# A graph network step: edge lists from the input, one reciprocal, gathered degrees, three looked-up source columns

### What is the reference?

```python
def layer0(x, src, dst):                       # N = 100000 nodes, D = 64, E = 25000 edges, dst sorted
    deg = ones(N).at[src].add(1)
    dinv = rsqrt(deg)
    y = segment_sum((dinv[src] * dinv[dst])[:, None] * x[src], dst, N)
    return y + (dinv * dinv)[:, None] * x
def layer1(x, e, src, dst):                    # e: (E, 32)
    h = gelu(concat([x[src], x[dst], e], 1) @ W_m1 + b_m1)
    boxes = segment_sum(gelu(h @ W_m2 + b_m2), dst, N)
    c = gelu(concat([x, boxes], 1) @ W_c1 + b_c1)
    return x + gelu(c @ W_c2 + b_c2)
x = layernorm(x + layer0(x, src, dst))
x = layernorm(x + layer1(x, edge_attr, src, dst))
```

### Which lines change?

The edge window and the sources are read from the input into their rows and patched at the edges, and no longer from a padded copy; the copies stay, in rows of 125 numbers. The early histogram tiles move behind the index work. The table of degrees takes the place of that of their inverse roots; the square root, one reciprocal and a Newton step go, and a gathered degree has its root taken with those looked up. Three source columns of four are looked up and one is gathered (before, two and two), the gathers of degrees are issued among those of rows, and the lookup's banks are handed out by half chunks, three in turn. In the dense passes the last layer's outputs go to banks 2 and 3 and no longer to the transposes' banks. The diff, cut:

```diff
-LS = 2
+LS = 3
...
-EARLY = 2
+GLEAD = 10
...
+        ps_o2 = ps[:, 2:4, :]
         ps_w = ps[0:D, 0, :]
         ps_ag = ps[:, 3, 0:EF]
-        look_bank = lambda s, t: (5, 6, 4, 7, 2, 1)[3 * s + t // 2]
-        ps_look = [[ps[:, look_bank(s, t), (t % 2) * LC:(t % 2 + 1) * LC] for t in range(TPC + LS)] for s in range(2)]
+        look_banks = ((5, 6), (4, 7), (2, 1))
+        ps_look = [[ps[:, pair[t // 2], (t % 2) * LC:(t % 2 + 1) * LC] for t in range(TPC)] for pair in look_banks]
...
+        def look_units(c):
+
+            first = units(c.back(1)) if c.n > -AHEAD else 0
+            targets, sources = (c.n, lcol, range(TPC)), (c.n + AHEAD, scol, range(TPC, TPC + LS))
+            return list(enumerate([unit for unit in (targets, sources) if 0 <= unit[0] < CH], first))
...
+            edge = RE * (ROWS - 1)
+            sp.dma_start(rwin[1:ROWS - 2, :], bass.AP(dst.tensor, RE - 1, [[RE, ROWS - 3], [1, RE + 2]])).then_inc(s_win, 16)
+            sp.wait_ge(s_edge, 3)
+            sp.dma_start(rwin[ROWS - 2:ROWS - 1, :],
+                         dst[edge - RE - 1:edge + 1].rearrange("(q e) -> q e", q=1)).then_inc(s_win, 16)
+            sp.dma_start(rwin[ROWS - 1:ROWS, 0:E - edge + 1],
+                         dst[edge - 1:E].rearrange("(q e) -> q e", q=1)).then_inc(s_win, 16)
+            sp.dma_start(rwin[0:1, 1:RE + 2], dst[0:RE + 1].rearrange("(q e) -> q e", q=1)).then_inc(s_win, 16)
+
             sp.wait_ge(s_guard, 3)
+            rows_of = lambda a: a.rearrange("(a b) c -> a (b c)", a=200)
+            flat = lambda a: a.rearrange("(a b) -> a b", a=200)
+            sp.dma_start(rows_of(dsts[1:E + 1, :]), flat(dst)).then_inc(s_dst, 16)
             sp.dma_start(dsts[E + 1:EP + 1, :], sort_s[0:EP - E, :]).then_inc(s_dst, 16)
             sp.dma_start(dsts[0:1, :], sort_i[0:1, 0:1]).then_inc(s_dst, 16)
             sp.dma_start(dsts[EP + 1:EP + 2, :], sort_i[0:1, 1:2]).then_inc(s_dst, 16)
-
-            full = E // RE
-            sp.wait_ge(s_hfill, 1)
-            sp.dma_start(rsrc[0:full, :], src[0:full * RE].rearrange("(q e) -> q e", e=RE)).then_inc(s_hsrc, 16)
...
+            act.wait_ge(s_edge, 4)
+            act.dma_start(rsorted[0:full, :], src[0:full * RE].rearrange("(q e) -> q e", e=RE)).then_inc(s_rows, 16)
+            act.dma_start(rsorted[full:full + 1, 0:E - full * RE],
+                          src[full * RE:E].rearrange("(q e) -> q e", q=1)).then_inc(s_rows, 16)
...
-            act.activation(zT[:, 1, 0:CH * J], deg[:, :], ACT.Sqrt).then_inc(s_root, 1)
-            act.wait_ge(s_dinv, 1)
-            act.dma_start(dinv_t.rearrange("(c p j) a -> p c (j a)", p=P, j=J),
-                          dinv[:, :].rearrange("p (c j) -> p c j", j=J)).then_inc(s_dt, 16)
+            act.dma_start(deg_t.rearrange("(c p j) a -> p c (j a)", p=P, j=J),
+                          deg[:, :].rearrange("p (c j) -> p c j", j=J)).then_inc(s_dt, 16)
...
-                    act.activation(zT[:, n.two, :], ps_xT.rearrange("p a b -> p (a b)"), ACT.Gelu,
+                    act.activation(zT[:, n.two, :], ps_o2.rearrange("p a b -> p (a b)"), ACT.Gelu,
...
-                    pe.wait_ge(d_og, n.n)
+                    pe.wait_ge(d_Ts, 2 * n.n)
...
-                    if q >= 2 or n.n >= 1:
+                    if q >= 2:
                         pe.wait_ge(d_cg, 4 * n.n + q - 1)
+                    elif n.n >= 1:
+                        pe.wait_ge(d_og, n.n)
...
-                    pe.wait_ge(d_cg, 4 * n.n + q + 1)
-                    mm = pe.matmul(ps[half * D:(half + 1) * D, i, :], wc2[0:HC, :],
+                    pe.wait_ge(d_cg, 4 * n.n + i + 3)
+                    mm = pe.matmul(ps_o2[half * D:(half + 1) * D, i, :], wc2[0:HC, :],
...
-                        pe.wait_ge(q_sel, b.n + AHEAD - 1)
-                    look(b, range(0 if b.real() else TPC, TPC + LS if b.back(-AHEAD).real() else TPC)).then_inc(q_look, 1)
+                    for unit, (_, _, tiles) in look_units(b):
+                        if unit >= 3:
+                            pe.wait_ge(q_sel, unit - 2)
+                        look(b, unit, tiles).then_inc(q_look, 1)
...
-            root = zT[:, 1, 0:CH * J]
             dve.wait_ge(s_hist, TILES)
-            dve.tensor_scalar(deg[:, :].rearrange("p (a b) -> p a b", a=2), hist, 1.0, None, ALU.add).then_inc(s_deg, 1)
-            dve.wait_ge(s_root, 1)
-            then(dve.reciprocal(dinv[:, :], root), s_deg, 2)
-            newton(dinv[:, :], deg[:, :], root, s_deg, 2)
-            dve.sem_inc(s_dinv, 1)
-
             a1, r1 = zT[:, 0, 0:CH * J], zT[:, 1, 0:CH * J]
-            then(dve.tensor_tensor(a1, dinv[:, :], dinv[:, :], ALU.mult), s_scale, 1)
-            then(dve.tensor_scalar(a1, a1, 1.0, None, ALU.add), s_scale, 2)
-            then(dve.tensor_tensor(a1, a1, a1, ALU.mult), s_scale, 3)
-            then(dve.reciprocal(r1, a1), s_scale, 4)
-            then(dve.tensor_scalar(eps_a[:, :], r1, EPS, None, ALU.mult), s_scale, 5)
+            by_bank = lambda a: a.rearrange("p (a b) -> p a b", a=2)
+            dve.wait_ge(s_same, 64)
+            dve.tensor_scalar(by_bank(a1), hist, 2.0, None, ALU.add).then_inc(s_scale, 1)
+            dve.tensor_scalar(by_bank(deg[:, :]), hist, 1.0, None, ALU.add).then_inc(s_deg, 1)
+            dve.wait_ge(s_scale, 1)
+            then(dve.reciprocal(r1, a1), s_scale, 2)
+            then(dve.tensor_scalar(a1, r1, -1.0, 1.0, ALU.mult, ALU.add), s_scale, 3)
+            then(dve.scalar_tensor_tensor(eps_a[:, :], a1, EPS, a1, ALU.mult, ALU.mult), s_scale, 4)
             dve.wait_ge(s_consts, 2)
             then(dve.tensor_tensor(centre[:, :], centre[:, :], ident[:, :], ALU.add), s_centre, 4)
             dve.tensor_copy(centre_z[0:D, :], centre[0:D, 0:D]).then_inc(s_centre, 1)
...
-                    dve.wait_ge(g_d[c.n % 4], 16 * (TPC - LS) * (c.n // 4 + 1))
-                    dve.tensor_copy(d_all[:, c.n * TPC:c.n * TPC + LS], rstds[other][:, 2 * TPC:ew]).then_inc(q_put, 1)
...
+                    ahead = m.back(-AHEAD)
+                    if ahead.real():
+                        k = ahead.n
+                        dve.wait_ge(g_d[k % 4], 16 * (TPC - LS) * (k // 4 + 1))
+                        dve.tensor_copy(evars[other][:, 2 * TPC + LS:ew], d_all[:, k * (TPC - LS):(k + 1) * (TPC - LS)])
+                    for unit, (n, at_col, tiles) in look_units(m):
+                        dve.wait_ge(q_look, unit + 1)
+                        for i, t in enumerate(tiles):
+                            tile = n * TPC + i
+                            ins = dve.scalar_tensor_tensor(l_sel[t], iota_cf[:, 0:LC], at_col[:, tile:tile + 1],
+                                                           ps_look[unit % 3][i], ALU.is_equal, ALU.mult,
+                                                           accum_out=evars[other][:, TPC + t:TPC + t + 1])
+                        ins.then_inc(q_sel, 1)
...
+            for c in range(CH + GLEAD):
+                if c < CH:
+                    rows_gathered(c)
+                if c == GLEAD:
+                    pool.wait_ge(s_dt, 16)
+                    settled(pool)
+                if c >= GLEAD:
+                    degrees_gathered(c - GLEAD)
```

More of the change, by code:

```diff
@@ L98, in build @@
         x1m = nc.dram_tensor("x1m", (N, D), F32).ap()
-        dinv_t = nc.dram_tensor("dinv_t", (CH * NCH, 1), F32).ap()
+        deg_t = nc.dram_tensor("deg_t", (CH * NCH, 1), F32).ap()
         srcs = nc.dram_tensor("srcs", (EP, 1), I32).ap()
@@ L114, in build @@
         x_e = x_all[:, :].rearrange("p (k t h f) -> p k t h f", t=TPC, h=2, f=D)
-        d_all = sb("d_all", [P, ECH * TPC])
+        d_all = sb("d_all", [P, ECH * (TPC - LS)])
         x_in = sb("x_in", [P, 4, FREE])
@@ L122, in build @@
         deg = sb("deg", [P, CH * J])
-        dinv = sb("dinv", [P, CH * J])
         eps_a = sb("eps_a", [P, CH * J])
@@ L135, in build @@
         vc_e = sb("vc_e", [P, 2, TPC, D])
-        sm = sb("sm", [P, 80])
+        sm = sb("sm", [P, 88])
         idx = sb("idx", [P, ECH, 16], I32)
@@ L269, in build @@
         s_deg = sem("s_deg")
-        s_dinv = sem("s_dinv")
-        s_root = sem("s_root")
+        s_edge = sem("s_edge")
         s_scale = sem("s_scale")
@@ L319, in build @@
         q_ed = sem("q_ed")
-        q_put = sem("q_put")
         q_step = sem("q_step")
@@ L371, in looked, with units @@
             return slice(0 if c.real() else EC, LW if c.back(-AHEAD).real() else EC)
+        def units(c):
+            return max(c.n + 1, 0) + min(c.n + AHEAD + 1, CH)
+        def look_units(c):
+            first = units(c.back(1)) if c.n > -AHEAD else 0
+            targets, sources = (c.n, lcol, range(TPC)), (c.n + AHEAD, scol, range(TPC, TPC + LS))
+            return list(enumerate([unit for unit in (targets, sources) if 0 <= unit[0] < CH], first))
         def rows_landed(c):
@@ L383, in _ @@
         def _(sp):
-            sp.dma_start(dsts[1:E + 1, :], dst.rearrange("(n a) -> n a", a=1)).then_inc(s_dst, 16)
```

(124 more changed lines are left out.)

### What did one profiled run look like?

One profiled execution on the slowest core, in us unless ns is written; L12 is line 12 of the kernel. 1 busy time (PEld: TensorE's weight loads), 2 busy tenths in 40 slices (PEclk: granted clock), 3 DMA queues, 4 the chain that ended last, 5 costly groups with the idle time before them and its releaser, 6 DMA issues. The chain is left out here.

```text
span 1509.6 us, 24308 instructions
## 1 busy us (share of the span) xinstructions
PE 1039.8 (69%) x6555; PEld 636.6 (42%) x6555; DVE 1160.7 (77%) x3800; ACT 864.0 (57%) x1784; POOL 1123.6 (74%) x1097
## 2 busy tenths in 40 slices
PE   0894577777773000788888875777756999999960
PEld 0221244444442000677777774344433555555530
DVE  1999799999999885599999999355553777777750
ACT  0694566666662110578888886566543666666630
POOL 1587777777777777777777777777777777777775
PEclk9997899999996555799999998999987999999985
DMA  6102355565557774322223231244334332322200
GB/s 157 28 20 33 95 177 191 192 191 184 183 178 248 262 238 137 108 56 54 62 71 74 71 73 42 78 136 136 106 95 99 80 79 75 76 75 75 72 19 7
DMA packets 120652, 163.53 MB, mean 108 GB/s; under 512 B 58886, under 2 KB 76301, under 8 KB 120449
## 3 DMA queue, kind: packets, MB, share of 16 engines
q10 hardware_dynamic: 32639, 99.12, 19.2%
q1 hardware_dynamic: 53398, 33.26, 9.7%
q0 software_dynamic: 34496, 29.76, 8.8%
HBM read 90.41 MB, written 77.51 MB: 111 GB/s over the span
## 5 line engine op out<-in xcount | busy, mean ns | idle before, releaser
L1426 POOL DMA_INDIRECT x_all<-in_x_dram,idx x392 | 428.1, 1092 | 164.3 <-issue 119.2
L1467 POOL DMA_INDIRECT out_dram<-x_all,idx x196 | 202.7, 1034 | 59.7 <-issue 57.9
L1458 POOL DMA_INDIRECT x_all<-x1t,idx x196 | 199.3, 1017 | 62.3 <-issue 52.4
L1446 POOL DMA_INDIRECT x1t<-x_all,idx x196 | 196.7, 1003 | 59.7 <-issue 56.1
L773 PE MATMUL ps<-xT,wx_d 64*96 64x512 f32 x392 | 136.3, 629 | 42.6 <-ACT cT L545 26.7
L805 PE MATMUL ps<-zT,sq 128*128 128x196 f16 x1200 | 113.2, 255 | 52.1 <-DVE zT L1249 27.4
L805 PEld LDWEIGHTS ps<-zT,sq 128*128 128x128 f16 x1200 | 106.4, 100 | 59.5 <-issue 52.4
L750 PE MATMUL ps<-ident,x_in 128*128 128x128 f32 x392 | 53.9, 282 | 99.9 <-ACT zT L556 38.9
L805 PE MATMUL ps<-zT,outb 128*128 128x196 f16 x1152 | 103.3, 248 | 25.8 <-DVE zT L1249 25.4
L1436 POOL DMA_INDIRECT d_all<-dinv_t,idx x98 | 92.9, 948 | 29.9 <-issue 26.2
L551 ACT ACTIVATE sq<-x_in 128x1024 f32<-128x1024 f32 x49 | 51.5, 1050 | 110.2 <-DVE x_in L1118 110.2
(11 more groups left out here) (187 smaller groups left out, 2642.0 us busy)
## 6 DMA issues: line engine op xcount, KB each, us to landing
x_in<-in_x_dram ACTq DMA_DIRECT2D x48, 512.0 KB, 4.0
x1t<-x_in ACTq DMA_DIRECT2D x48, 512.0 KB, 4.6
out_dram<-outb ACTq DMA_DIRECT2D x48, 512.0 KB
x_in<-next_t SPq DMA_DIRECT2D x49, 256.0 KB
x1m<-x_in ACTq DMA_DIRECT2D x17, 512.0 KB, 4.2
x_in<-x1m ACTq DMA_DIRECT2D x17, 512.0 KB, 3.6
x_all<-in_x_dram,idx POOLq DMA_INDIRECT x392
cT<-look_t SPq DMA_DIRECT2D x49, 128.0 KB
```

The source lines that it names most:

```text
L1426: pool.indirect_dma_start(x_e[:, c, t, h, :], None, x, at(c, h * TPC + t)).then_inc(g_x[c % 4], 16)
L1446: pool.indirect_dma_start(x1t, at(c, 2 * TPC + t), x_e[:, c, t, 1, :], None, bounds_check=N - 1, oob_is_err=False).then_inc(q_sc[c % 4], 16)
L1458: pool.indirect_dma_start(x_e[:, k, t, 0, :], None, x1t, at(k, t)).then_inc(r_ga[n % 4], 16)
L1467: pool.indirect_dma_start(out, at(k, 3 * TPC + t), x_e[:, k, t, 0, :], None, bounds_check=N - 1, oob_is_err=False).then_inc(r_sc[n % 4], 16)
```

### How long did it take before?

| | |
|---|---|
| time, median of 3 runs | 1514.4 us (1510.19 to 1515.09) |
| the profiled execution | 1511.23 us, span 1509.6 us |
| busy TensorE / VectorE / ScalarE / GpSimd | 1039.8 / 1160.7 / 864.0 / 1123.6 us |
| dense pass, first instruction of VectorE | 149.56 us |

### What was expected?

GpSimd's indirect transfers were taken to set the end, with VectorE's work freeing them; 30 us of slack plus 30 us from an earlier sums pass gave 60 us, so 1514.4 - 60 = 1454 us, range 1430 to 1478 us.

### Faster or slower?

The edit cost 2.0% of the run time.

The changed kernel takes 1543.7 us (median of 4 runs, 1540.67 to 1546.28) against 1514.72 us (4 runs). The ratio is 1.0198, with a 95% interval of 1.0171 to 1.0224: 2% slower. The profiled execution has a span of 1539.0 us against 1509.6 us.

A forecast was written before the change was run, and what follows sets the result against it.

The forecast's parts named there:

- The end of the sums pass: VectorE's last mask: forecast 30 us earlier, near 916 us, with the scatters following at once.
- GpSimd sets the end: Whole kernel: GpSimd issues indirect transfers almost without a pause from its first gather, so it bounds the time.
- The slack of 30 us for VectorE: Sums pass: VectorE's last mask at 945.7 us, scatters until 975.5 us, leaving VectorE some 30 us behind GpSimd.
- half of the degree gathers and an earlier start: GpSimd: 49 of 98 degree gathers gone, 61 us, and first gather 30 us earlier; 91 us alone, not all collectable.
- the scatters end 4 us behind the mask: End of the sums pass: last mask near 916 us, scatters done near 920 instead of 977 us.
- The third lookup: Sums pass: at most 0.42 us per chunk over 49 chunks, up to 20 us, less a dropped copy: 15 us lost.
- strongest way to the other side: Three lookups and their banks stall TensorE and VectorE 1.5 us more per chunk, 74 us, ending at 1528 us; slower: 0.03.
- Separate output banks in the dense pass: Dense pass: they take part of the 38.9 us that transposes waited for the Gelu; 10 us gained for VectorE.
- The setup: Before the dense pass: GpSimd's first gather 30 us earlier; VectorE's dense start about 35 us earlier, 25 us of it setup.
- VectorE's first comparison: Setup: with the edge window read from the input, it comes near 7 us instead of 31.95 us.
- the first gather: Setup on GpSimd: it comes near 20 us instead of 50.09 us, 30 us earlier.
- the two later GpSimd stages: After the scatters: they keep their lengths, as the late dense chunks speed up too.

### Why was the prediction wrong?

I forecast 1454 us (1430 to 1478) and the kernel took 1543.7 us: slower, where I had given faster a chance of 0.95.

**The main cause.** The lookup's results now go to three half-chunk sets of banks in turn, where there had been two whole sets. So in the sums pass TensorE's source lookup waits for a set that VectorE has only just read, and the transposes that VectorE needs next stand behind that lookup in TensorE's program. VectorE waited 0.98 us per steady chunk, 42.1 us in all; the pass grew from 293.3 to 340.3 us. With these transposes alone moved ahead of the lookup the kernel took 1496.02 us, 47.7 us less, and the pass 296.9 us. A second loss, of 15 to 18 us, came from the dense pass, where TensorE's granted clock fell in over half of the chunks.

**The end of the sums pass, forecast 30 us earlier, came 45 us later.** The 75.3 us between are 8.6 us of setup, 27.9 us of the dense pass (17.9 us lost instead of 10 us gained), 6.8 us between the dense pass and the first mask, to which I had given nothing, and 32.0 us of the sums pass (47.0 us lost instead of 15 us). The 6.8 us are nearly absent with two columns looked up instead of three (79.6 us from the last dense chunk to the first mask, against 78.4 us before the change and 85.2 us after it), so most of them go with the third column.

**GpSimd sets the end: right before the change. The slack of 30 us for VectorE: mis-sized, and used up.** It was forecast that half of the degree gathers and an earlier start would free GpSimd by 91 us. They did: its last degree gather came at 628.2 instead of 719.1 us. The sum was luck in part: the start gave 22.4 us instead of 30 us, and the gathers made up for it, with 10 us less busy time in the row gathers (418.2 instead of 428.1 us), which I had not forecast. GpSimd then stood idle 183 us among the scatters instead of 60. That VectorE would limit the gain was foreseen. Only the end of the sums pass counted. But of the 30 us by which the last scatter started behind the last mask (VectorE's last instruction of the sums pass) before, some 14 us are no slack: after the change, with GpSimd waiting for VectorE all through the pass, its last scatter still started some 14 us behind the last mask (1004.6 and 991.0 us). The last chunks of the pass have no sources to look up, their masks come 2.8 to 4.1 us apart, and four scatters take some 5.2 us; so a backlog forms. I had let the scatters end 4 us behind the mask.

**The third lookup, priced at 15 us, with nothing for the new banks: the step that failed.** I added up VectorE's instructions and kept the pace of a pass in which VectorE was never waiting. As work the price was too high: with the wait gone the pass was only 3.6 us longer than before. But I put the wait that the new banks bring at nothing, since I didn't follow who waits for whom under them. Three half-chunk sets in turn hold one and a half chunks, where two whole sets held two. With only two source columns looked up on the new banks, the pass was still 18.5 us longer than before (311.8 us), VectorE waited 26.8 us for the transposes, and the kernel took 1507.36 us. My "strongest way to the other side" named this stall, at 1.5 us a chunk and 1528 us, and I gave it 3 chances in 100 without having drawn the loop. It was 1 us a chunk; the other losses brought the time above 1528 us.

The Trainium skill (TensorE: Matmul & The Clock Gate, Step-by-step: what each phase is for) states that matmuls stay in program order and only weight loads are pulled ahead. The trace agrees: the four transposes ran at 803.49 us, right behind the lookup that started at 801.34, though VectorE was waiting for them; by that rule a wait inside the lookup is a wait for all that stands behind it.

**Separate output banks in the dense pass, put at 10 us gained: the sign was wrong.** I took the 38.9 us that transposes had waited for the Gelu as time to be had. VectorE, not TensorE, was the pace there, 98% busy (48.84 of 50 us). So even in the chunks that kept their clock the gain was only 0.05 us (9.64 instead of 9.69 us). In 15 of 27 chunks TensorE's granted clock fell from 1.00 to 0.50 while the last layer ran, and these took 10.3 or 11.9 us; on average a chunk took 10.18 us instead of 9.68, some 15 us over 30 steps. With the banks alone put back the clock stayed at 1.00 and the kernel took 1525.84 us, 17.9 us less.

**The setup, put at 30 us for GpSimd and 35 us for VectorE: mis-sized.** They came to 22.4 and 26.4 us. VectorE's first comparison came at 7.2 us, as forecast. But the first gather came 20.5 us behind it; it had been 18.1 us before the change, and I had allowed some 13 us, without a reason. VectorE waited 6.39 us for the sources' rows, which landed only at 20.8 us:

```profile
7.21 0.43 DVE L962 TENSOR_TENSOR zT<-xT 98x256 f32<-98x256 int32 x1 [3.00 <-DMA xT<-in_dst_dram]
...
20.79 0.43 DVE L1021 TENSOR_TENSOR zT<-xT 98x256 f32<-98x256 int32 x1 [6.39 <-DMA xT<-in_src_dram]
```

**What is left without both stalls.** With the transposes moved and the dense banks put back the kernel took 1481.1 us, 27 us more than the forecast. The sums pass ended 15 us later than forecast (930.8 instead of 916 us), the scatters 10 us further behind it (14 instead of 4 us), and the two later GpSimd stages took 533.0 instead of 530.2 us.

### What carries over to other kernels?

When a buffer is handed out in smaller units, or shared by more work, find for every wait which instruction frees it, and then read what stands behind the waiting instruction on its own engine. Put what another engine needs next ahead of the work that may have to wait: here the kernel took 47.7 us less with four transposes of 0.46 us in all moved. A wait seen on an engine that isn't the pace is not time to be had, and on TensorE a new order of the matmuls can cost the granted clock, which makes it the pace: so read the clock chunk by chunk and not as a mean.

### What did the runs show of the hardware?

The granted clock of TensorE fell in the dense pass though nothing made the engine idle for longer. In the changed kernel TensorE was busy 255.2 of 300 us there at a mean granted clock of 0.88; before it was busy 221.6 of 285 us at 1.00. Part of the higher busy time is the low clock itself, but in a chunk that kept 1.00 the engine was about as busy as before (7.73 of 9.63 us, before 7.53 of 9.69 us). The kernel before had idle times of 0.86 and 1.30 us in each chunk and kept 1.00. In the changed kernel the last layer that began at 304.83 us had 0.86 and 0.36 us of idle time ahead of it and lost the clock; the one at 295.20 us had the same two and kept it. The chunks came in series: three in a row kept the clock, then four or five lost it. So the idle times order neither the kernels nor the chunks of one kernel. What the low clock costs can be read off: the eight matmuls of the last layer took 1.94 us at 1.00 and 3.14 to 3.30 us where the clock fell within them.

The Trainium skill (TensorE: Matmul & The Clock Gate, A second HAM failure mode: psum-queue depth-cycling) tells of a kernel whose clock swung between its two levels because of short idle times between groups of matmuls. The trace agrees with the swing, at 0.50 and 1.00 within one chunk. With the banks and waits as before the swing was gone; what in the new order of the matmuls brings it about stays open.
